# Order of work in the third stage of a decoder kernel, and its cumulative sum in two matmuls

**Profile.** How to read it: one execution, slowest core, us unless ns; L and a number is a source line. 1 busy time by engine, 2 the same in 40 slices (tenths; PEclk the granted TensorE clock), 3 DMA queues, 4 the chain that set the end, 5 groups by cost and what they waited for, 6 DMA issues and landing times.

```text
span 4532.5 us, 65649 instructions
## 1 busy us (share of the span) xinstructions
PE 3762.8 (83%) x23808; PEld 2978.4 (66%) x23808; DVE 2369.1 (52%) x5180; ACT 1389.3 (31%) x2643; POOL 723.0 (16%) x598
## 2 busy tenths in 40 slices
PE   5777777776789988998998777768759999999995
PEld 3555555554566666676676565555558888888884
DVE  4554455453365555556555334544455555555556
ACT  1333332232234333333432222222223333333331
POOL 0000000000111111111111000000023333333332
PEclk8888888887889998998998877766679999999997
DMA  3112212203665766676575110111030000000001
GB/s 96 29 27 46 46 37 46 46 22 121 136 179 131 155 188 162 145 186 176 134 161 160 57 43 29 48 34 34 10 107 11 10 14 10 14 10 10 14 7 38
DMA packets 155526, 332.32 MB, mean 73 GB/s; under 512 B 21290, under 2 KB 67370, under 8 KB 147250
## 3 DMA queue, kind: packets, MB, share of 16 engines
q1 hardware_dynamic: 155442, 331.19, 28.1%
HBM read 259.28 MB, written 71.86 MB: 73 GB/s over the span
## 4 chain that ended last, share of the span: by engine, by line
issue 49%; PE 38%; DVE 5%; POOL 5%; ACT 2%; DMA 1%; SPq 1%; POOLq 0%; DVEq 0%; ACTq 0%
PE PS L2170 16%; PE PS L2181 8%; PE PS L1530 2%; PE PS L1653 1%; PE PS L1633 1%; POOL rstd L455 1%; PE PS L1628 1%; PE PS L419 1%; POOL k_low L1316 1%; POOL xb L1333 1%; PE PS L1535 1%; POOL xb L1325 1%; POOL q_low L1316 1%; PE PS L1136 1%; PE PS L1512 1%
## 5 line engine op out<-in xcount | busy, mean ns | idle before, releaser
L386 DVE TENSOR_REDUCE neg_max<-PS 128x4 f32<-128x1024 f32 (+1 forms) x384 | 431.8, 1131 | 264.8 <-PE PS L210 261.9
L359 ACT ACTIVATE prob<-PS 128x512 f32<-128x512 f32 (+1 forms) x768 | 389.9, 560 | 351.5 <-PE PS L238 350.9
L2252 DVE SCALAR_TENSOR_TENSOR acc<-PS,route,acc 128x256 f32<-128x256 f32 x1088 | 451.2, 477 | 52.5 <-PE PS L2181 47.5
L2293 POOL TENSOR_TENSOR h_low<-hidden_t,h_high 128x512 fp32r<-128x512 f32 x272 | 352.4, 1296 | 737.0 <-ACT h_high L2218 737.0
L455 POOL TENSOR_TENSOR rstd<-var_eps,minus_half 128x2 f32<-128x2 f32 (+1 forms) x128 | 95.8, 748 | 2340.8 <-DVE var_eps L442 2340.8
L2170 PE MATMUL PS<-x_high,w_high 128*128 128x512 f32 x1088 | 427.5, 393 | 28.0 <-DVEq L2271 28.0
L2170 PE MATMUL PS<-x_low,w_high 128*128 128x512 f32 x1088 | 427.0, 393 | 0.0
L2170 PE MATMUL PS<-x_high,w_low 128*128 128x512 f32 x1088 | 423.7, 389 | 0.0
L2243 DVE TENSOR_TENSOR hidden_t<-silu_g,PS 128x512 f32<-128x512 f32 x272 | 187.2, 688 | 434.3 <-ACT silu_g L2216 434.3
L2216 ACT ACTIVATE silu_g<-PS 128x512 f32<-128x512 f32 x272 | 162.8, 599 | 552.8 <-PE PS L2170 552.8
L2181 PE MATMUL PS<-w_high,h_low 128*128 128x256 f32 x1088 | 307.9, 283 | 0.0
(11 more groups left out here) (329 smaller groups left out, 6961.6 us busy)
## 6 DMA issues: line engine op xcount, KB each, us to landing
w_down<-in_f_down SPq DMA_DIRECT2D x32, 1408.0 KB, 9.7
w_up<-in_f_up SPq DMA_DIRECT2D x32, 1028.0 KB, 10.3
w_qkv<-in_f_qkv SPq DMA_DIRECT2D x32, 898.0 KB, 12.0
stacked_k<-scratch_k_high SPq DMA_DIRECT2D x96, 256.0 KB, 14.6
w_out<-in_f_out SPq DMA_DIRECT2D x32, 640.0 KB, 14.5
stacked_q<-scratch_q_high SPq DMA_DIRECT2D x64, 256.0 KB, 8.0
w_expert<-in_experts SPq DMA_DIRECT2D x34, 384.0 KB, 3.0
stacked_k<-scratch_k_low SPq DMA_DIRECT2D x48, 256.0 KB, 20.5
```

What stands on the lines that cost most here:

```text
L359: act.activation(prob[:, n % PROBS, :, 0:win], src, ACT.Exp, scale=scale).then_inc(a["exp"].sem, 1)
L386: dve.tensor_reduce(neg_max[:, h:h + 2, :].rearrange("p h q -> p (h q)"), src, AX.X, ALU.max, negate=True).then_inc(a["max"].sem, 1)
L2252: last = dve.scalar_tensor_tensor(out=acc[:, tile, :], in0=PS[:, 4 + 2 * (n % 2) + t // 2, (t % 2) * DIM:(t % 2 + 1) * DIM], scalar=route4 ...
L2293: pool.tensor_tensor(h_low[:, n % SLOTS, :], hidden_t[:, n % 2, :], h_high[:, n % SLOTS, :].bitcast(F32), ALU.subtract).then_inc(four["low ...
```

**Starting point.**

- time of the kernel before, median of 3: 4551.62 us (4542.18 to 4554.33)
- profiled execution, time: 4534.67 us
- its span: 4532.5 us
- mean granted TensorE clock: 0.869
- TensorE (PE) busy: 3762.8 us, 83%
- VectorE (DVE) busy: 2369.1 us, 52%
- ScalarE (ACT) busy: 1389.3 us, 31%
- GpSimd (POOL) busy: 723.0 us, 16%
- third stage in the trace: about 2560 to 3330 us

**Computes.**

```python
x = _layernorm(x + attn(x, W_qkv))                 # causal softmax attention, one head
ig, fg = gates of concat([x, ctx, ctx])            # input and forget gates, 4 heads
log_fg = log_sigmoid(fg); cs = cumsum(log_fg, axis=2)
log_D  = where(ltr, cs - cs.T, -inf) + ig.T
m      = max(log_D, -1);  D = exp(log_D - m)
C      = (qh @ kh.T / sqrt(DH)) * D                # q = x, k = v = ctx
norm   = maximum(abs(sum(C, -1)), exp(-m))
h      = (C / (norm + EPS)) @ vh                   # then normalised per head, times outnorm_scale
x = _layernorm(x + h)
scores = sigmoid(x @ gate_w.T)                     # 2 of 4 groups, then 8 of 32 experts, their weights
```

**Modification.** The stage's pipeline gets a fourth part. Projections, scores, their row maxima and exponentials of a pair move one step ahead (`ahead`, pair `step + 1`). Attention values, gates and sources (`first`, pair `step`) are placed call by call between the mixing tiles of pair `step - 1` (`mixed`), on PE, ACT and DVE. The transposed result and the logits of pair `step - 2` (`behind`) come after the sources. The projections are evicted in halves of one bank each, with a semaphore count for each half. The choice of experts is cut in two calls. The cumulative sum is done with two matmuls for all four tiles and not six. Loads of the context are waited for separately. The loop has one more step, with only `ahead` in it.

```diff
@@ -1405,18 +1405,20 @@
+            ("k", 2), ("v", 2), ("scores", 2), ("max", 4), ("exp", 4), ("turned", 2), ("probT", 2),
             ("out", 2), ("x4", 1), ("x4turned", 1), ("x4T", 1),
             ("gates", 1), ("abs", 1), ("fexp", 1), ("flog", 1), ("logf", 1), ("cum", 1), ("source", 1),
...
+        def parts3(step):
+
+            return tuple(0 <= step + 1 - n < PAIRS for n in range(4))
...
             def turn_result(it):
 
                 pe.wait_ge(*three["x5"](it, 2))
-                if it + 1 < PAIRS:
-                    pe.wait_ge(*three["sourceT"](it + 1, 1))
+                if it + 2 < PAIRS:
+                    pe.wait_ge(*three["sourceT"](it + 2, 1))
+                else:
+                    pe.wait_ge(*three["lexp"](it - 1, 1))
                 pe_turn(pe, y, 0).then_inc(three["x5turned"].sem, 1)
...
                 if part == 0:
                     pe.wait_ge(*in3t(it, 16))
-                    if it >= 2:
-                        pe.wait_ge(*three["lexp"](it - 2, 1))
-                    elif it == 1:
-                        pe.wait_ge(*three["sourceT"](0, 1))
-                else:
-                    pe.wait_ge(*three[("q", "k")[part - 1]](it, 1))
-                if part < 2:
-                    for n in range(2):
+                    if it >= 3:
+                        pe.wait_ge(*three["lexp"](it - 3, 1))
+                    elif it >= 1:
+                        pe.wait_ge(*three["sourceT"](it - 1, 1))
+                for n in range(2):
+                    if part:
+                        pe.wait_ge(*three[("q", "k")[part - 1]](it, n + 1))
+                    if part < 2:
                         blk = 2 * part + n
                         for ki in range(KT):
                             last = pe.matmul(PS[:, n, :], aw[:, ki, blk * P:(blk + 1) * P], xT[:, ki, :],
                                              start=(ki == 0), stop=(ki == 1))
-                else:
-                    for t in range(TILES):
-                        for ki in range(KT):
-                            last = pe.matmul(PS[:, t // 2, (t % 2) * DIM:(t % 2 + 1) * DIM], xT[:, ki, tokens(t)],
-                                             aw[:, ki, 2 * DIM:3 * DIM], start=(ki == 0), stop=(ki == 1))
...
             def cumulate(it):
 
                 pe.wait_ge(*three["logf"](it, 1))
-                for s in range(2):
-                    pe.matmul(PS[:, 1, 2 * s * NH:(2 * s + 1) * NH], upto[:, :], log_f[:, 2 * s, :],
-                              start=True, stop=True)
-                    pe.matmul(PS[:, 1, (2 * s + 1) * NH:(2 * s + 2) * NH], ones[:, :], log_f[:, 2 * s, :],
-                              start=True, stop=False)
-                    last = pe.matmul(PS[:, 1, (2 * s + 1) * NH:(2 * s + 2) * NH], upto[:, :], log_f[:, 2 * s + 1, :],
-                                     start=False, stop=True)
+                pe.matmul(PS[:, 1, 0:TILES * NH], upto[:, :], log_f[:, :, :].rearrange("p t h -> p (t h)"),
+                          start=True, stop=False)
+                second = PS[:, 1, 0:TILES * NH].rearrange("p (s t h) -> p s t h", s=2, t=2)[:, :, 1, :]
+                last = pe.matmul(second, ones[:, :], log_f[:, :, :].rearrange("p (s t) h -> p s t h", t=2)[:, :, 0, :],
+                                 start=False, stop=True)
                 last.then_inc(three["cum"].sem, 1)
 
...
@@ -1654,44 +1672,47 @@
                                          c3[it % 2][:, 2 * s + kt, h * DH:(h + 1) * DH], start=(kt == 0), stop=(kt == t % 2))
                 last.then_inc(three["h"].sem, 1)
 
-            for i in range(PAIRS + 2):
-                ahead, now, behind = i < PAIRS, 1 <= i <= PAIRS, i >= 2
+            for step in range(-1, PAIRS + 2):
+                ahead, first, mixed, behind = parts3(step)
+                if mixed:
+                    mix_scores(step - 1, 0)
+                if first:
+                    turn_prob(step)
+                if mixed:
+                    mix_scores(step - 1, 1)
+                if first:
+                    attend(step)
+                if mixed:
+                    mix_values(step - 1, 0)
+                if first:
+                    context_gates(step)
+                    turn_attended(step)
+                if mixed:
+                    mix_scores(step - 1, 2)
+                if first:
+                    own_gates(step)
+                if mixed:
+                    mix_values(step - 1, 1)
+                if first:
+                    cumulate(step)
+                if mixed:
+                    mix_scores(step - 1, 3)
+                if first:
+                    turn_source(step)
                 if behind:
-                    turn_result(i - 2)
-                if now:
-                    mix_scores(i - 1, 0)
+                    turn_result(step - 2)
+                if mixed:
+                    mix_values(step - 1, 2)
                 if behind:
-                    result_logits(i - 2)
-                if now:
-                    mix_scores(i - 1, 1)
+                    result_logits(step - 2)
                 if ahead:
-                    project(i, 0)
-                if now:
-                    mix_values(i - 1, 0)
+                    project(step + 1, 0)
+                if mixed:
+                    mix_values(step - 1, 3)
                 if ahead:
-                    project(i, 1)
-                if now:
-                    mix_scores(i - 1, 2)
-                    mix_values(i - 1, 1)
-                if ahead:
-                    project(i, 2)
-                if now:
-                    mix_scores(i - 1, 3)
-                if ahead:
-                    scores(i)
-                if now:
-                    mix_values(i - 1, 2)
-                if ahead:
-                    turn_prob(i)
-                if now:
-                    mix_values(i - 1, 3)
-                if ahead:
-                    attend(i)
-                    context_gates(i)
-                    turn_attended(i)
-                    own_gates(i)
-                    cumulate(i)
-                    turn_source(i)
         def act_phase3(act):
...
             def projected(it, part):
 
-                act.wait_ge(*three[("qp", "kp", "vp")[part]](it, 1))
-                if part == 2:
-                    act.activation(av[:, :, :], PS[:, 0:2, :].rearrange("p b (t f) -> p (b t) f", t=2), ACT.Copy)\
-                        .then_inc(three["v"].sem, 1)
-                else:
-                    act.activation((qT, kT)[part][:, :, :], PS[:, 0:2, :], ACT.Copy,
-                                   scale=(float(DIM) ** -0.5, 1.0)[part]).then_inc(three[("q", "k")[part]].sem, 1)
+                for n in range(2):
+                    act.wait_ge(*three[("qp", "kp", "vp")[part]](it, n + 1))
+                    if part == 2:
+                        act.activation(av[:, 2 * n:2 * n + 2, :], PS[:, n, :].rearrange("p (t f) -> p t f", t=2), ACT.Copy)\
+                            .then_inc(three["v"].sem, 1)
+                    else:
+                        act.activation((qT, kT)[part][:, n, :], PS[:, n, :], ACT.Copy,
+                                       scale=(float(DIM) ** -0.5, 1.0)[part]).then_inc(three[("q", "k")[part]].sem, 1)
 
...
                 act.activation(hsq[:, pair, :], hm[:, pair, :], ACT.Square).then_inc(three["hsq"].sem, 1)
 
-            for i in range(PAIRS + 2):
-                ahead, now, behind = i < PAIRS, 1 <= i <= PAIRS, i >= 2
+            for step in range(-1, PAIRS + 2):
+                ahead, first, mixed, behind = parts3(step)
+                if mixed:
+                    mix_exp(step - 1, 0)
+                if first:
+                    prob_turned(step)
+                if mixed:
+                    mix_exp(step - 1, 1)
+                    mix_turned(step - 1, 0)
+                    mix_out(step - 1, 0)
+                if first:
+                    turned_attended(step)
+                if mixed:
+                    mix_turned(step - 1, 1)
+                if first:
+                    log_forget(step)
+                if mixed:
+                    mix_out(step - 1, 1)
+                    mix_exp(step - 1, 2)
+                    lower_limit(step - 1, 0)
+                if first:
+                    turned_source(step)
+                if mixed:
+                    mix_exp(step - 1, 3)
+                    squares(step - 1, 0)
                 if behind:
-                    turned_result(i - 2)
-                if now:
-                    mix_exp(i - 1, 0)
+                    turned_result(step - 2)
+                if mixed:
+                    mix_turned(step - 1, 2)
+                    mix_out(step - 1, 2)
                 if behind:
-                    logit_exp3(i - 2)
-                if now:
-                    mix_exp(i - 1, 1)
+                    logit_exp3(step - 2)
                 if ahead:
-                    projected(i, 0)
-                if now:
```

(252 more changed lines are left out.)

2 lines of the change are left out of this document (1 added, 1 removed).

**Forecast.** TensorE with its own waits was taken to bound the third stage; -12, +6, -2 and -8 us made -16 us a step, over seven to eight steps about -117 us: 4435 us, range 4375 to 4520 us.

**After the run.** Run time went down by 0.54%.

The changed kernel took 4523.86 us (median of 5, 4517.23 to 4527.7) against 4551.62 us (median of 5, 4542.18 to 4556.42). The ratio is 0.9946 with a 95% interval of 0.9931 to 0.9962: 28 us faster, where 117 us were forecast. Its profiled execution took 4517.23 us, with a span of 4515.1 us and a mean granted clock of 0.862 (0.869 before). The profiled execution of the kernel before took 4534.67 us, less than any of its timed runs, so the two traces differ by 17.4 us and not by the 28 us of the medians; what follows explains these 17.4 us.

The account below looks back on a forecast made before the run.

Parts of the forecast that it names:

- the 9 and 3 us gaps in the gate chain go: Third stage, PE's waits for log_f and the gates: mixing tiles between the gate steps remove them almost whole, -12 us a step.
- New waits of 4 us at the first mixing transposes and 2 us at the sources: Third stage, PE behind VectorE's list with score maxima at its end: some 4 and 2 us, together +6 us a step.
- Half of the clock's cost comes back, -8 us a step: Third stage, TensorE's clock: low level costs about 15 us a step; shorter gaps return half, -8 us.
- Some 45 us of a step run at the low level, 68 us are work and 20 us waiting: Kernel before, third stage's loop: a step of 88.7 us, split so from PE's busy time and a mean clock of 0.72.
- Four matmuls less in the sum, -2 us a step: Third stage, cumulative sum on PE: four of the six matmuls go, -2 us a step.
- The gap might only move, and the clock stay low: Third stage, VectorE's list order: tail delays next step's mixing by over 20 us, about 4590 us; chance of slower 0.07.

**Why the prediction was wrong.**

The main cause of the small gain is TensorE's granted clock. The change took 8.7 us of waiting out of each step of the stage (22.1 to 13.4 us), but PE's busy time rose from 65.4 to 71.8 us a step as its mean granted clock fell from 0.71 to 0.66, that is, more of the step at 1.2 and less at 2.4 GHz. What shows it is not only the trace. When TensorE was given eight extra, useless matmuls a step, which shortened one new wait from 3.57 to 1.73 us, the kernel became 26 us faster (4498.25 against 4523.86 us). The mean clock over its steps was 0.72, PE was busy for 68.4 us a step, and the matmuls right behind the wait went from 5.44 to 2.86 us.

Point by point:

- *TensorE and its waits bound the stage; the 9 and 3 us gaps in the gate chain go.* Right: the wait for log_f, 54.3 us in 550 us of trace, vanished, and that for the gates fell from 17.3 to 2.6 us.
- *New waits of 4 us at the first mixing transposes and 2 us at the sources.* Right for the first, 3.6 us; the sources waited 0.8 us, as before. Not foreseen was the 3.57 us wait in front of the attention values, which ScalarE's order makes: the eviction of the transposed probabilities stands behind exponentials that hang on VectorE's tail of the previous step. Moving that eviction forward, alone, gave 34 us (4490.09 us). Together the waits came out better than forecast: 8.7 us less a step, where -12 and +6 us make 6 us less.
- *Half of the clock's cost comes back, -8 us a step.* This is the step that failed. The gap was counted by its length, and shorter gaps were taken to mean more time at the high clock. The kernel before had its long waits in one place, and ran at the high level through most of the 40 us between the projections and that place. The new order puts its two 3.6 us waits some 20 and 30 us behind the point in the projections at which the clock comes up. It falls in the first, comes back for some 3 us by the end of the attention values, just when the second wait begins, and from there to the next projections it stays down. The term came out at about +8 us (+6.4 us of PE time, in spite of 1.7 us less to do), 16 us a step from the forecast.
- *Some 45 us of a step run at the low level, 68 us are work and 20 us waiting.* By the prediction's own clock of 0.72 it is 50 us of 88.7. Over whole steps 65.4 us are work and 22.1 us waiting, where the prediction read 68 and 20 us from a window of 79 us. Neither explains the miss.
- *Four matmuls less in the sum, -2 us a step.* Right in size where it stood alone: put into the old order by itself it gave 20 us (4528.77 us). In the new order it had the wrong sign: with the old six-matmul sum the new order took 4509.51 us, 14 us less than with the new sum. There the transposes of y and the logits took 1.07 and 1.92 us, against 1.94 and 3.57 us with the new sum, so the loss is again the clock's. Why the clock stays down with less work isn't shown. TensorE arrives early and waits 0.76 us, but with the eight extra matmuls and the new sum it waited 0.74 us in the same place, and the logits took 1.93 us.
- *The gap might only move, and the clock stay low.* That rival was near the truth in its mechanism. It was priced as a wait of over 20 us; two of 3.6 us were enough to take back most of the gain that was forecast. With both of them taken away, by one call moved on ScalarE and one on VectorE, the kernel took 4451.68 us, inside the range that was forecast.

The Trainium skill, "TensorE: Matmul & The Clock Gate", section "What's actually happening", says that "the default state is throttled, and activity releases the throttle". The trace agrees as far as the direction goes: the clock went to 0.50 inside a wait and came back to 1.00 in the projections. How busy TensorE was in a stretch doesn't tell the stretches apart here: it was busy for 26.29 of 31 us at a mean clock of 0.89, and for 45.33 of 54 us at 0.53. The Trainium skill, on the same page, section "A second HAM failure mode: psum-queue depth-cycling", describes a kernel whose clock swings because TensorE idles briefly and often between groups of matmuls. The like was seen here: with both long waits taken away (4451.68 us) the clock still fell behind waits of 1.12 and 0.69 us.

What stays open: what exactly brings the clock down where no long wait stands. Short waits and small matmuls stand together there, and no run separated them. Open too is what brings it up: the changed kernel and the one with the eight extra matmuls run the same matmuls with the same waits from the context gates on, for 36.3 us up to just before the logits, and the logits took 3.57 us in the one and 1.93 us in the other.

**What to carry to other kernels.**

Where the granted clock moves inside a stage, the terms of a sum don't add: price a reordering also by where its waits fall relative to the dense matmuls, and not by their total alone. After a pipeline change, look at what stands ahead of each eviction in an in-order engine's list, since one call that waits for a slow chain holds back an independent one; here two such swaps were worth 72 us, more than twice the change itself. And try the parts of a change singly as well as together, because an optimisation that is right alone (20 us) can cost in the new order (14 us).

**What the runs showed of the hardware that was not expected.**

Adding matmuls made a kernel faster, twice: eight products more a step gave 26 us, and four sum matmuls more a step gave 14 us. In the second case the granted clock rose in a stretch of small matmuls, without projections, after 12.3 us of work without a wait; in the same place, broken by a 0.76 us wait, it stayed at 0.50. That wait alone can't be the reason, as the clock rose behind a 0.74 us wait there when the eight products were added. In the changed kernel the clock was at 1.00 for some 3 us while TensorE stood idle, and had fallen when work came. In one step of the kernel with the eight products a wait of 3.62 us passed at 1.00 and the first transposes behind it took 0.66 us; two steps on, the same transposes behind the same wait took 1.11 us.
